# An adaLN block with routed experts: one register load for the experts of four tiles, rings of four groups, stores four groups behind

**Profile.** The page is one execution under the profiler, slowest core; times in us unless marked ns, Lnnn a source line. Parts: engine busy times, 40 slices in busy tenths (PEclk is TensorE's granted clock), DMA queues, the critical chain, the costliest instruction groups (busy, mean ns, idle before and its releaser), DMA issues.

```text
span 388.6 us, 5375 instructions
## 1 busy us (share of the span) xinstructions
PE 263.4 (68%) x1467; PEld 205.5 (53%) x1467; DVE 162.9 (42%) x659; ACT 137.0 (35%) x358; POOL 129.2 (33%) x150
## 2 busy tenths in 40 slices
PE   6786845888329783926577777458597605878993
PEld 4455434757328573523376546347596504755763
DVE  4748753724203445836453722540022500011755
ACT  2222323417214363222165415215424402444550
POOL 5002460451000171477610375077720047300430
PEclk9888685969857998866999989957959955899999
DMA  6599615240252322211835242265733257421121
GB/s 218 164 394 394 231 58 185 83 142 29 96 188 88 110 69 63 104 46 49 254 104 189 91 150 76 90 213 161 228 118 117 74 182 230 138 69 47 54 56 54
DMA packets 51851, 52.54 MB, mean 135 GB/s; under 512 B 4568, under 2 KB 46944, under 8 KB 51568
## 3 DMA queue, kind: packets, MB, share of 16 engines
q1 hardware_dynamic: 43424, 42.28, 32.6%
q0 software_dynamic: 3584, 7.35, 6.6%
q10 hardware_dynamic: 4816, 2.58, 2.3%
HBM read 19.30 MB, written 14.91 MB: 88 GB/s over the span
## 4 chain that ended last, share of the span: by engine, by line
PE 24%; issue 11%; SPq 9%; DMA 6%; DVE 6%; POOL 5%; ACT 2%; ACTq 0%; POOLq 0%; DVEq 0%
PE y L905 11%; PE hidden L905 9%; DMA xg<-h_slots 5%; SPq L338 4%; SPq L336 4%; POOL h_slots L414 4%; PE hidden L1010 2%; ACT relu L522 1%; DVE yq L760 1%; POOL yg L426 1%; DMA h_slots<-h,slot 1%; PE bank_b L905 1%; PE bank_a L905 1%; DVE acc L765 1%; DVE part L778 1%
## 5 line engine op out<-in xcount | busy, mean ns | idle before, releaser
L905 PE MATMUL y<-w,relu 128*128 (+1 forms) x484 | 83.7, 307 | 36.5 <-ACT relu L522 14.9
L905 PEld LDWEIGHTS y<-w,relu 128*128 128x128 f32 x484 | 67.9, 207 | 52.9 <-issue 52.8
L414 POOL DMA_INDIRECT h_slots<-h,slot x56 | 55.0, 982 | 86.5 <-issue 50.2
L522 ACT ACTIVATE relu<-hidden,wst 128x128 f32<-128x128 f32 x182 | 56.5, 364 | 66.1 <-PE hidden L905 64.3
L426 POOL DMA_INDIRECT yg<-y_slots,slot x56 | 54.0, 964 | 75.7 <-DMA y_slots<-yq 30.4
L905 PE MATMUL hidden<-xgT,wst 128*128 128x128 f32 x364 | 65.5, 310 | 3.6 <-issue 2.9
L905 PEld LDWEIGHTS hidden<-xgT,wst 128*128 128x128 f32 x364 | 57.1, 224 | 5.5 <-issue 4.2
L760 DVE TENSOR_TENSOR yq<-y,wst 128x512 f32<-128x512 f32 (+1 forms) x24 | 15.9, 664 | 95.6 <-PE y L905 95.6
L1010 PE MATMUL hidden<-ident,xg 128*128 128x128 f32 x91 | 18.8, 342 | 40.0 <-DMA xg<-h_slots 40.0
L513 ACT COPY xgT<-hidden 128x512 f32<-128x512 f32 (+1 forms) x24 | 13.5, 563 | 65.1 <-PE hidden L1010 65.1
L1010 PEld LDWEIGHTS hidden<-ident,xg 128*128 128x128 f32 x91 | 13.2, 175 | 42.9 <-issue 42.9
(11 more groups left out here) (140 smaller groups left out, 355.1 us busy)
## 6 DMA issues: line engine op xcount, KB each, us to landing
wst<-wall SPq DMA_DIRECT2D x91, 193.0 KB, 2.2
xg<-h_slots SPq DMA_DIRECT2D x19, 256.0 KB, 3.1
y_slots<-yq SPq DMA_DIRECT2D x19, 256.0 KB, 2.3
h_slots<-zeros SPq DMA_DIRECT2D x2, 1536.0 KB, 14.8
rows<-mod_rows SPq DMA_DIRECT2D x1, 3072.0 KB, 15.7
out_dram<-x_all ACTq DMA_DIRECT2D x7, 256.0 KB, 2.3
wall<-w1t_dram SPq DMA_DIRECT2D x1, 1024.0 KB, 9.3
rows<-mod_rows SPq DMA_DIRECT2D x2, 512.0 KB, 6.5
```

Of the source, the lines that this page charges most:

```text
L414: nc.gpsimd.indirect_dma_start(h_slots[c % 2], bass.IndirectOffsetOnAxis(ap=slot[:, g, j, k:k + 1], axis=0), h2[:, g % 4, j, :], None).the ...
L522: last = nc.scalar.activation(relu[:, u % 2, hb, 0:P], ps[:, hb * P:(hb + 1) * P], ACT.Relu, bias=staged[:, hb:hb + 1])
L905: return nc.tensor.matmul(dst, lhsT, rhs, start=start, stop=stop)
```

**Timings so far.**

| | before |
|---|---|
| median of 3 runs | 394.96 us |
| profiled execution, its own time | 390.4 us |
| its span | 388.6 us |
| granted TensorE clock, mean | 0.831 |
| PE / PEld busy | 263.4 us (68%) / 205.5 us (53%) |
| DVE / ACT / POOL busy | 162.9 / 137.0 / 129.2 us |
| HBM | 88 GB/s over the span |

**Computes.**

```python
x = L0_attn_x_seq                                   # 16 x 256 x 128
mod = (_silu(L0_c) @ L0_wmod).reshape(16, 6, 1, -1)
sa, ca, ga, sb, cb, gb = (mod[:, i] for i in range(6))
...                                                 # |ga|, |gb| at least 0.25
h = _layernorm(x) * (1 + ca) + sa
x = x + ga * attention(h)       # causal, linear: q, k relu; k scaled by reverse cumulated gates; num / denom
h = _layernorm(x) * (1 + cb) + sb
x = x + gb * ffn(h)

def ffn(x):                                         # E = 8 experts, K = 2, H = 256
    w, idx = top_k(x @ Wg.T + bg, 2);  w = softmax(w)
    y_e = relu(x @ W1[e].T + b1[e]) @ W2[e].T + b2[e]
    return sum over the two chosen e of w_e * y_e
```

**Change tried.** SP and PE read the experts of a whole quad with one register load. wst, xg and yq have four buffers. SP stores quad q - 4 right before it stages quad q, with no regard to chunks. Some early tiles share memory with later ones (acc with zeros; wm and the rows of the modulation with yg). W2 is still addressed by the register.

```diff
-RING = 3
+RING = 4
...
-MAX_TILES = max(TILES)
-SLOTS = (MAX_TILES + Q - 1) // Q * Q * P
+MAX_TILES = (max(TILES) + Q - 1) // Q * Q
+SLOTS = MAX_TILES * P
...
-        acc = sb("acc", [P, J, D])
+        acc = zeros[:].rearrange("p (j d) -> p j d", j=J)
+        early = yg[:].rearrange("p g j k d -> p (g j k) d")
+        wm = early[:, 0:6, :]
...
             def stage(q):
...
-                for i in range(quad.size):
-                    e = sp.value_load(tile_expert[0:1, quad.chunk, quad.first + i:quad.first + i + 1],
-                                      min_val=0, max_val=E - 1)
+                _, experts = nc.values_load_multi_w_load_instructions(
+                    tile_expert[0:1, quad.chunk, quad.first:quad.first + quad.size], engines=(mybir.EngineType.SP,),
+                    min_val=0, max_val=E - 1)
+                for i, e in enumerate(experts):
                     sp.dma_start(wst[:, r, i, :], wall[:, bass.ds(e, 1), :].rearrange("p e n -> p (e n)")).then_inc(
                         w_loaded[r], 16)
...
             sp.wait_ge(in_w1, 16)
+            sp.wait_ge(in_w2, 16)
             sp.wait_ge(in_b2, 16)
             sp.wait_ge(b1_placed, 1)
-            for c, last in enumerate(LAST_QUAD):
-                first = LAST_QUAD[c - 1] + 1 if c else 0
-                for q in range(first, last + 1):
-                    stage(q)
-                    if q >= first + 2:
-                        store_y(q - 2)
-                store_y(last - 1)
-                store_y(last)
+            for q in range(len(QUADS)):
+                if q >= RING:
+                    store_y(q - RING)
+                stage(q)
+            for q in range(len(QUADS) - RING, len(QUADS)):
+                store_y(q)
...
             def output(u):
...
-                    e = pe.value_load(tile_expert[0:1, unit.chunk, unit.tile:unit.tile + 1], min_val=0, max_val=E - 1)
+                    if unit.place == 0:
+                        quad = QUADS[unit.quad]
+                        _, experts[:] = nc.values_load_multi_w_load_instructions(
+                            tile_expert[0:1, quad.chunk, quad.first:quad.first + quad.size],
+                            engines=(mybir.EngineType.PE,), min_val=0, max_val=E - 1)
+                    e = experts[unit.place]
```

More of the change, by code:

```diff
@@ L35 @@
 Q = 4
-WALL = H + D + HB
-RING = 3
+B2_AT, B1_AT = H, H + D
+WALL = B1_AT + HB
+RING = 4
 CHUNKS = ((0,), (1,), (2, 3), (4, 5), (6,))
@@ L172, in adaln_block @@
         c_silu = sb("c_silu", [P, B])
[L173 to L176, removed]
         r_out = sb("r_out", [B, 4, D])
@@ L241, in adaln_block @@
         scaled = sb("scaled", [P, J, D])
-        acc = sb("acc", [P, J, D])
+        acc = zeros[:].rearrange("p (j d) -> p j d", j=J)
+        early = yg[:].rearrange("p g j k d -> p (g j k) d")
+        wm = early[:, 0:6, :]
+        r_raw = early[0:B, 6:10, :]
+        r_sign, r_abs = early[0:B, 10:12, :], early[0:B, 12:14, :]
         def bank(name):
@@ L324, in _ @@
             sp.dma_start(w2[:].rearrange("p e h n -> p (e h n)"), w2t).then_inc(in_w2, 16)
-            sp.dma_start(wall[:, :, H:H + D],
+            sp.dma_start(wall[:, :, B2_AT:B1_AT],
                          b2[0:E, :].rearrange("e d -> (e d)").partition_broadcast(P).rearrange(
@@ L458, in _ @@
             nc.scalar.activation(c_sig[:], c_in, ACT.Sigmoid).then_inc(c_sig_done, 1)
-            nc.scalar.copy(wall[:, :, H + D:WALL], b1.rearrange("p (e h) -> p e h", e=E)).then_inc(b1_placed, 1)
+            nc.scalar.copy(wall[:, :, B1_AT:WALL], b1.rearrange("p (e h) -> p e h", e=E)).then_inc(b1_placed, 1)
             def modulate(g, dst, ps, shift_at, done):
@@ L519, in relu_of @@
                     ps = hidden_ps[RING_AT["unit", u, 0] % 2]
-                    staged = wst[:, unit.quad % RING, unit.place, H + D:WALL]
+                    staged = wst[:, unit.quad % RING, unit.place, B1_AT:WALL]
                     for hb in range(HB):
@@ L544, in _ @@
             act.wait_ge(rows_mm, 1)
-            nc.scalar.copy(r_raw[:].rearrange("b m d -> b (m d)"), bank_e[0:B, :]).then_inc(rows_taken, 1)
+            nc.scalar.copy(r_raw.rearrange("b m d -> b (m d)"), bank_e[0:B, :]).then_inc(rows_taken, 1)
             a_of(0)
@@ L750, in start_sums @@
                 dve.wait_ge(b2_mm, 1)
-                nc.vector.tensor_copy(acc[:].rearrange("p j d -> p (j d)"), bank_d[:]).then_inc(acc_step, 1)
+                nc.vector.tensor_copy(acc.rearrange("p j d -> p (j d)"), bank_d[:]).then_inc(acc_step, 1)
             def take_y(u):
@@ L760, in take_y @@
                     nc.vector.tensor_tensor(yq[:, q % RING, 0:size, :], y_ps[:, 0:size * D].rearrange("p (j d) -> p j d", j=size),
-                                            wst[:, q % RING, 0:size, H:H + D], ALU.add).then_inc(y_taken, 1)
+                                            wst[:, q % RING, 0:size, B2_AT:B1_AT], ALU.add).then_inc(y_taken, 1)
                     return
@@ L841, in make_rows @@
                 two = r_raw[:, 0:4:3, :]
-                nc.vector.tensor_scalar(r_sign[:], two, 0.0, 2.0, ALU.is_ge, ALU.mult).then_inc(rows_step, 1)
-                nc.vector.scalar_tensor_tensor(out=r_abs[:], in0=two, scalar=-1.0, in1=two, op0=ALU.mult,
+                nc.vector.tensor_scalar(r_sign, two, 0.0, 2.0, ALU.is_ge, ALU.mult).then_inc(rows_step, 1)
+                nc.vector.scalar_tensor_tensor(out=r_abs, in0=two, scalar=-1.0, in1=two, op0=ALU.mult,
                                                op1=ALU.max).then_inc(rows_step, 1)
@@ L847, in make_rows @@
                 dve.wait_ge(rows_step, 2)
-                nc.vector.tensor_scalar_max(r_abs[:], r_abs[:], G_LEAST).then_inc(rows_step, 1)
+                nc.vector.tensor_scalar_max(r_abs, r_abs, G_LEAST).then_inc(rows_step, 1)
                 dve.wait_ge(rows_step, 3)
-                nc.vector.scalar_tensor_tensor(out=r_out[:, 0:4:3, :], in0=r_sign[:], scalar=-1.0, in1=r_abs[:],
+                nc.vector.scalar_tensor_tensor(out=r_out[:, 0:4:3, :], in0=r_sign, scalar=-1.0, in1=r_abs,
                                                op0=ALU.add, op1=ALU.mult).then_inc(rows_ready, 1)
@@ L1028, in hidden @@
                     mm(ps[:], wall[:, unit.expert, hb * P:(hb + 1) * P], h2T[:]).then_inc(z_mm, 1)
+            experts = []
             def output(u):
@@ L1055, in ffn @@
                 for u in units_of(period, slot_no):
-                    if UNITS[u].expert is None and UNITS[u].tile == 0:
+                    if u == 0:
+                        pe.wait_ge(in_w2, 16)
+                    if UNITS[u].tile == 0:
                         pe.wait_ge(experts_known, UNITS[u].chunk + 1)
-                        if u == 0:
-                            pe.wait_ge(in_w2, 16)
                     for q in prefetched(u):
```

**Estimate beforehand.** The prediction took PE to bound the kernel where the change acts, much of its time there being waiting. It summed 25 + 5 - 8 = 22 us saved, giving 373 us, range 361 to 387.

**Outcome.** Faster: a run takes 3.5% less time than it did.

The changed kernel takes 380.37 us (median of 3 runs, 377.90 to 381.80) against 394.96 us before: a ratio of 0.9648, with a 95% interval of 0.9573 to 0.9722. The profiled execution took 381.8 us, its span is 380.0 us, and the mean granted TensorE clock is 0.815 (0.831 before). In some executions of any of these kernels the granted clock is lower and the time some per cent longer; ratios and their intervals leave those out, medians and ranges in us hold them.

The account below looks back on a forecast made before the run.

Parts of the forecast that it names:

- 25 of the 40.0 us for which PE waits for scattered rows will go.: PE's waits for rows from h_slots: staging the next chunk early removes 25 of 40.0 us, the 9.65 us idle included.
- PE's own register loads, 91 before and 24 after, give 5 us.: PE's sequencer ahead of the second matmuls: fewer loads, partly hidden behind the hidden matmuls, save 5 of 10.9 us.
- One load for four takes 2 us off each staging.: SP's four weight copies: each holds about 0.6 us of register load, so one load saves about 2 us per later staging.
- The last store of chunk 1 now waits for three stagings of chunk 2, which holds up the gather of group 1 and rstd behind it; 8 us are lost.: Store order on SP, gather on POOL: gather comes 12 to 14 us later; 8 us not covered by earlier stagings is lost.
- The stretch around chunks 1 to 3 is bound by VectorE and POOL, so that early staging frees nothing: 400 us.: Rival at chunks 1 to 3: late gather costs 14 us, last boundary gives only 9.65; 400 us, no separate chance given.

**Why the prediction was right in direction and 7 us too low.**

The main cause of the outcome: the new order of staging and storing lets SP stage the next chunk while PE computes the present one. With this order and four buffers, but one register load for each tile, the kernel took 369.60 us (0.9437 of before); with four buffers and the old order it took 395.13 us (1.0117; another chip). That is a gain of about 25 us, and the loss by the one store that the new order makes late is already taken off it. In the changed kernel 14.6 us of it are left, because the loads of four take some 10 us back.

- *25 of the 40.0 us for which PE waits for scattered rows will go.* Right in mechanism, sized too small. PE's waits for these rows fell by 34.8 us, from 40.0 to 5.2 us. The 9.65 us of idleness at the fourth boundary vanished entirely: the rows were fetched 20 us ahead. With the late store put right and the loads of four still in, the kernel took 355.79 us against 391.84 us, and 361.39 against 396.42 us on a second chip: order and buffers are worth at least 35 us.
- *PE's own register loads, 91 before and 24 after, give 5 us.* This step failed, in sign. The prediction counted loads, but a load is not what costs most: the TENSOR_LOAD takes 0.30 us for one value and 0.33 us for four. Each value is followed by a range check of about 0.33 us, and there are 91 of those before and after. The change puts the checks of a whole group in a row behind the wait for the output bank. Before, only the first tile's check stood there, and the other three followed another tile's matmuls. PE's waits on its own sequencer rose from 10.9 to 34.5 us; part of this was waiting on VectorE before, and all waits ahead of the second matmuls, without the new stall of 13.9 us, rose by 8.6 us. The two loads of four alone, put into the kernel before, made it 404.60 us against 391.84 us. Without the range checks, and else as changed, the kernel took 342.48 us (0.8779).
- *One load for four takes 2 us off each staging.* Mis-sized: 0.8 us (4.83 to 4.02 us), since the checks stayed: the load is cheap, and all four checks are still made.
- *The last store of chunk 1 now waits for three stagings of chunk 2, which holds up the gather of group 1 and rstd behind it; 8 us are lost.* Right in mechanism, mis-sized. The gather started at 189.90 and not 182.10 us although the scatter in front of it ended 9 us earlier; PE then stood for 13.9 us. With these stores put ahead of the staging the kernel took 361.39 us, against 378.97 us for the changed kernel on the same chip: 17.6 us, and 19.6 us between the profiled executions. The prediction took the earlier stagings to cover a part, but POOL's and ScalarE's queues pass the whole delay on to the attention of the group after it.
- *The stretch around chunks 1 to 3 is bound by VectorE and POOL, so that early staging frees nothing: 400 us.* This was the rival. Its second half, the full price of the late gather, came true; its first half did not, as the 35 us show.

So the sum 25 + 5 - 8 had a first term that measured at least 35, a second that measured about -10, and a third that measured -18. That it came within 7 us of the result is in part luck, since the errors cancel. What the loads of four cost inside the changed kernel is known less well than the others: 380.37 and 378.97 us with them against 369.60 us without, but not on one chip; the interval of the first (0.9573 to 0.9722) lies clear of that without (0.9347 to 0.9527), that of the second (0.9457 to 0.9724) overlaps it. That they cost rather than save is shown by the 404.60 us.

A fourth term, the TensorE clock, the prediction put at nothing. All kernels run the same 1467 matmuls, but PE's busy time and the mean granted clock of the profiled executions differ:

| | span, us | PE busy, us | granted clock |
|---|---|---|---|
| before | 388.6 | 263.4 | 0.831 |
| changed | 380.0 | 269.1 | 0.815 |
| changed, one load for each tile | 365.2 | 253.5 | 0.883 |
| changed, stores of chunk 1 early | 352.7 | 251.8 | 0.869 |
| changed, no range checks | 341.1 | 245.9 | 0.863 |

So 5.7 us of PE's gain were lost again in slower matmuls. Of the 14.8 us between the changed kernel and the one with a load for each tile, PE's busy time accounts for all (15.6 us), and of the 38.9 us that the range checks are worth in these profiles it is 23.2 us. How the clock falls is seen behind the long stall of the changed kernel: granted 1.00 (2.4 GHz) from 190 to 191 us, then PE idle for 13.87 us, then 0.50 (1.2 GHz) from 204.7 to 212 us, where four matmuls take 1.22 us that take 0.61 to 0.71 us otherwise, and 1.00 again from 218 to 222 us. From 178 to 261 us the mean is 0.75, against 0.90 from 173 to 242 us with the early stores. The Trainium skill, page "TensorE: Matmul & The Clock Gate", section "Loop structure matters more than you think", gives a long DMA wait in front of every matmul as what makes PE go cold; behind this wait, which is for ScalarE's relu, the trace agrees. That the many shorter waits on the checks lower the clock in the same way fits the table, but no run here separates them.

**What to carry to other kernels.**

In a queue that works in program order, an early fetch for the next stage must not stand in front of a store on which the present one waits: look up who consumes each delayed store, and what stands behind that consumer in its own queue. Before merging register loads, count what comes with each value: here a load of four took 0.03 us longer than a load of one, and each value's range check 0.33 us. It matters where the checks stand, too: as many of them, gathered behind a wait and no longer spread over the tiles, made the kernel before some 13 us slower. A deeper ring alone showed no gain (395.13 us against 393.32 us on the same chip) while the order of the queue kept the buffers empty. And compare the busy time of the same matmuls in two profiles: a change in waits can come back as a change in clock.

**What the runs showed of the hardware.**

- A load of one value into a register takes 0.27 us on SP and 0.30 us on PE, of four 0.31 and 0.33 us. The Trainium skill, page "DMA: Bandwidth & Descriptors", section "Latency and other measured facts", gives a floor of about 600 ns for tensor_load, which the compiler amortizes by unrolling four times. The trace does not agree for the instruction alone, which takes half of that here, 0.30 us on PE; 0.6 us is what load and check took together (129.0 to 129.6).
- The range check shows as register operations of 0.15 us and an assertion of 0.018 us, but the checks of four values on PE start 0.33 us apart (118.8 to 119.8), so about half of that spacing is in no duration that the profile shows. Taking all 182 checks (91 on each of SP and PE) out of the changed kernel moved the ratio to before from 0.9591 or 0.9648 to 0.8779.
